# Output products of three recurrence tiles move from VectorE to GpSimd in a two-layer vision tower

## What was changed

The products by C of tiles 6, 8 and 9 are made by GpSimd, from a copy of C in SBUF (`c_sb`) that ScalarE makes of the last two groups' C banks, one copy behind the dA of tile 6 and one behind that of tile 9. GpSimd makes the product of tile 6 ahead of the input of tile 10, that of tile 8 ahead of the input of tile 11, and that of tile 9 last. TensorE sums in a new order (`SUMMED`), 7 before 6 and 10 before 9. There are eight `hs` buffers in place of six. B of groups 2 and 3 is spread ahead of the sums of tiles 1 and 2 (before: behind those of tiles 1 and 4), and ScalarE copies it behind the dA of tiles 4 and 5 (before: of tiles 4 and 7).

```diff
+POOLED = (6, 8, 9)
+SUMMED = (0, 1, 2, 3, 4, 5, 7, 6, 8, 10, 9, 11)
...
-        HS = 6
+        HS = 8
...
+        c_sb = [early[:, n * SG * T:(n + 1) * SG * T] for n in range(2)]
...
+        c_copied, pooled = signal("c_copied"), signal("pooled")
...
+        def by_vector(n):
+            return sum(m not in POOLED for m in range(n + 1))
...
             def sum_states(n):
                 g, c = divmod(n, CH)
-                pe.wait_ge(hc_ready, n + 1)
+                if n in POOLED:
+                    pe.wait_ge(pooled, POOLED.index(n) + 1)
+                else:
+                    pe.wait_ge(hc_ready, by_vector(n))
                 for j in range(SG):
                     if n == TILES - 1 and j == SG // 2:
-                        pe.wait_ge(hc_ready, TILES + 1)
+                        pe.wait_ge(hc_ready, by_vector(n) + 1)
 
                     ins = mm(YS[c], ident, hs[n % HS][:, j * T:(j + 1) * T], g == 0 and j == 0 and c != 1,
-                             n in (TILES - 2, TILES - 1) and j == SG - 1)
+                             n in SUMMED[-2:] and j == SG - 1)
                 ins.then_inc(y_sum, 1)
...
-            for n in range(TILES):
+            for n in SUMMED:
+                if n in (1, 2):
+                    pe.wait_ge(b_copied[n], 1)
+                    spread(n + 1, 0)
                 sum_states(n)
                 g = n // CH
-                if n % CH == 1 and 0 < g + 1 < GROUPS - 1:
-                    pe.wait_ge(b_copied[g + 1], 1)
-                    spread(g + 2, 0)
                 if n % CH == CH - 1 and g + 2 < GROUPS:
                     spread(g + 2, 1)
...
                 if n == 2:
                     copy_b(1)
-                elif n > CH and n % CH == 1 and n // CH + 1 < GROUPS:
-                    copy_b(n // CH + 1)
+                if n == 4:
+                    copy_b(2)
+                if n == 5:
+                    copy_b(3)
+                if n in (6, 9):
+                    g = n // 3
+                    act.wait_ge(c_mm, g + 1)
+                    act.activation(c_sb[g % 2][:, :], CS[g % 2][:, :], ACT.Copy).then_inc(c_copied, 1)
...
-                if 0 < n <= LAG:
+                if 0 < n <= LAG and n - 1 not in POOLED:
                     state_out(n - 1)
                 if n >= LAG:
                     state_out(n)
...
+            def pooled_out(n):
+
+                g = n // CH
+                pool.wait_ge(c_copied, g - 1)
+                pool.wait_ge(scanned, n + 1)
+                G.tensor_tensor(hs[n % HS][:, :], hs[n % HS][:, :], c_sb[g % 2][:, :], ALU.mult).then_inc(pooled, 1)
+
             for n in range(1, TILES):
                 g, c = divmod(n, CH)
+                if n >= 10:
+                    pooled_out(POOLED[n - 10])
...
+            pooled_out(POOLED[2])
```

## The program it belongs to

```python
Bm = softmax(xp[..., :D_STATE]); Cm = xp[..., D_STATE:2 * D_STATE]
delta = softplus(xp[..., 2 * D_STATE:] @ W_dt + b_dt)
def step(h, t):
    dt, Bt, Ct, ut = t
    dA = jnp.exp(dt[:, :, None] * A)
    h = dA * h + dt[:, :, None] * Bt[:, None, :] * ut[:, :, None]
    y = jnp.einsum('bs,bds->bd', Ct, h)
    return (h, y)
y = y * silu(z)
return y @ W_out
```

## The kernel as it stood

| | before |
|---|---|
| median of the timed runs (lowest to highest) | 139.18 us (138.35 to 141.5) |
| the profiled execution's time | 139.11 us |
| its span on the slowest core | 137.1 us |
| spans of the 8 cores | 135.0 to 137.1 us |
| busy share of the span: TensorE, VectorE, ScalarE, GpSimd | 90%, 48%, 42%, 17% |
| where the recurrence lies in the span | about 94 to 117 us |

### One profiled run, no edit

How to read it: one execution, slowest core, us unless ns; L and a number is a source line. 1 busy time by engine, 2 the same in 40 slices (tenths; PEclk the granted TensorE clock), 3 DMA queues, 4 the chain that set the end, 5 groups by cost and what they waited for, 6 DMA issues and landing times.

```text
span 137.1 us, 2703 instructions; the slowest of 8 cores (135.0 to 137.1 us)
## 1 busy us (share of the span) xinstructions
PE 123.8 (90%) x1063; PEld 96.3 (70%) x1063; DVE 65.7 (48%) x183; ACT 58.2 (42%) x172; POOL 23.8 (17%) x35
## 2 busy tenths in 40 slices
PE   7999979979998999999999998999987968799870
PEld 3344447836775589899999994898676756589750
DVE  0048834432363561111020123549999999457581
ACT  3044312641433259540905800499978874011200
POOL 1010104401300500000000001001899640100001
PEclk9999999999999999999999999999999999999998
DMA  4899999999999999999962000000000000000000
GB/s 105 182 285 326 289 238 305 222 269 398 266 344 329 336 349 311 278 222 201 236 163 76 0 5 0 0 0 0 5 0 0 2 0 2 0 5 0 0 0 29
DMA packets 5566, 19.80 MB, mean 144 GB/s; under 512 B 1161, under 2 KB 1810, under 8 KB 5042
## 3 DMA queue, kind: packets, MB, share of 16 engines
q1 hardware_dynamic: 5554, 19.63, 50.9%
HBM read 19.53 MB, written 0.10 MB: 143 GB/s over the span
## 4 chain that ended last, share of the span: by engine, by line
PE 44%; DVE 17%; issue 15%; DMA 10%; ACT 6%; SPq 4%; POOL 2%; POOLq 0%; DVEq 0%; ACTq 0%
PE mid L360 26%; PE bank L360 17%; DMA late<-in_tok_w 10%; DVE w L1260 9%; DVE w L1272 3%; SPq L321 2%; POOL rstd L1359 1%; ACT early L858 1%; POOL w L1408 1%; ACT L917 1%; ACT mid L954 1%; DVE w L1204 1%; ACT w L915 1%; PE bank L370 1%; SPq L320 1%
## 5 line engine op out<-in xcount | busy, mean ns | idle before, releaser
L360 PE MATMUL mid<-w,he 128*128 128x192 f32 x96 | 16.1, 326 | 0.0
L360 PE MATMUL bank<-h2T,w 128*128 128x128 f32 (+1 forms) x96 | 16.0, 280 | 0.0
L360 PE MATMUL mid<-h2T,w 128*128 128x128 f32 (+1 forms) x96 | 15.8, 283 | 0.0
L360 PE MATMUL mid<-const-bfloat16-1.0 128*128 128x512 bf16 x48 | 14.9, 438 | 0.8 <-PEq L1511 0.8
L360 PEld LDWEIGHTS mid<-w,he 128*128 128x128 f32 x96 | 15.5, 190 | 0.0
L1260 DVE TENSOR_TENSOR_SCAN w<-mid,w 128x512 f32<-128x512 f32 x12 | 14.6, 1218 | 0.6 <-ACT mid L954 0.3
L954 ACT ACTIVATE mid<-w,decay 128x120 f32<-128x120 f32 x48 | 14.4, 350 | 0.9 <-DVE w L1260 0.9
L1191 DVE SCALAR_TENSOR_TENSOR acc<-mid,cw,acc 128x192 f32<-128x192 f32 x8 | 3.3, 418 | 23.5 <-PE mid L360 23.5
L1359 POOL TENSOR_TENSOR rstd<-mv,half_neg 128x1 f32<-128x1 f32 x4 | 2.2, 547 | 68.5 <-DVE mv L1056 68.5
L360 PEld LDWEIGHTS bank<-h2T,w 128*128 128x128 f32 (+1 forms) x96 | 13.1, 189 | 0.5
L360 PEld LDWEIGHTS mid<-h2T,w 128*128 128x128 f32 (+1 forms) x96 | 13.0, 189 | 0.7 <-issue 0.2
(11 more groups left out here) (249 smaller groups left out, 195.5 us busy)
## 6 DMA issues: line engine op xcount, KB each, us to landing
w<-in_w SPq DMA_DIRECT2D x4, 1152.0 KB, 27.0
w<-in_w1a SPq DMA_DIRECT2D x4, 768.0 KB, 23.2
late<-in_tok_w SPq DMA_DIRECT2D x6, 480.0 KB, 9.5
w<-in_w1b SPq DMA_DIRECT2D x4, 384.0 KB, 23.9
qkv_w<-in_qkv SPq DMA_DIRECT2D x2, 432.0 KB, 16.7
late<-in_f SPq DMA_DIRECT2D x2, 432.0 KB, 21.1
f_w<-in_f SPq DMA_DIRECT2D x1, 864.0 KB, 20.3
xdt_wT<-in_xdt_wT SPq DMA_DIRECT2D x1, 576.0 KB, 14.0
```

Of the source, the lines that this page charges most:

```text
L360: return nc.tensor.matmul(o, l, r, start=first, stop=last)
```

## Timing with the edit

Run time went down by 1.5%.

The kernel after takes 136.91 us (median of 4 runs, 136.71 to 137.34), beside 139.11 us for the kernel before. The ratio is 0.9854, with a 95% interval of 0.9825 to 0.9884: faster by 1.5%, about 2.0 us. A second timing on another occasion gave a ratio of 0.986 (0.9823 to 0.9897).

What follows compares the result with a forecast made beforehand. VectorE sets the recurrence's pace, busy 7.87 of 8.00 us. Three products give 1.8 us, less 0.5 for scan 10's wait and 0.3 for crowded sums: about 1.0 us gained, 138.2 us, range 137.2 to 139.6.

Steps and rivals of the forecast that it cites:

- A product on VectorE costs the chain 0.6 us, three are worth 1.8 us.: VectorE's chain in the recurrence: a product ahead of a scan costs about 0.6 us, three at most 1.8 us.
- Nothing else is gained on VectorE.: VectorE's chain: only the three products gain, at most 1.8 us; earlier B is credited only with ending GpSimd's 1.50 us wait.
- Scan 10 waits 0.5 us for its dA behind the copy of C.: ScalarE: the copy of C, about 0.6 us, stands ahead of tile 10's dA, so scan 10 waits some 0.5 us.
- The sums of tiles 10 and 9 crowd the last one and lose 0.3 us.: TensorE at the recurrence's end: at about 1 us per sum, tiles 10 and 9 close before the last lose 0.3 us.
- GpSimd as the way to a slower kernel: GpSimd needs about 1.9 us per operation, tile 9's product comes after 115 us: 139.9 us; slower by over 2%: 0.05.
- GpSimd and VectorE did not collide at SBUF.: Part of the slower case: GpSimd meeting VectorE at SBUF, or reading two full operands, needs about 1.9 us.

## Review

### Why the prediction missed

The forecast was 138.2 us with a range of 137.2 to 139.6; 136.9 us were measured. The direction and the main mechanism were right; the sum of the gain failed: 1.0 us forecast, 1.50 us measured in the stretch it spoke of, and about 2 us in the whole time. It put at nothing the late dA that the earlier B repairs (0.30 us measured), it took the wait of scan 10 behind the copy of C as 0.5 us where 0.25 were measured, and it put at nothing what changed outside the recurrence, where about 0.5 us more were gained (the interval of the ratio allows 1.6 to 2.4 us in all), whose cause, or whether it is chance, stays open.

The main cause of the measured gain is that VectorE, which has no gaps in the recurrence, loses three products of 0.60 us each from the path to the last scan, and that the earlier B lets GpSimd make them without holding the inputs up. With the earlier B alone, a core gained 0.29 us from the first scan to its last instruction; with the products alone 0.17 us; with both 1.50 us (42.97 to 41.47).

Term by term:

- *A product on VectorE costs the chain 0.6 us, three are worth 1.8 us.* Right, by luck in part. Scans with a product between them start 1.71 us apart, without one 1.11 us: 0.60 us each. The forecast worked its price out from two wrong figures that cancelled. The 1.86 us from scan 7 to scan 8 held a wait of 0.15 us for the dA of tile 8, and scans in a row were taken as 1.25 us apart, where the trace after shows 1.11 for scans that do not need each other's result.
- *Nothing else is gained on VectorE.* The forecast gave the earlier B no price on this side, and this step failed. ScalarE had stood still for 1.01 us ahead of each of two copies of B, until TensorE had spread B, and the dA of tiles 5 and 8 came 0.15 us late each. With the early B alone this came back (0.29 us in all). It could be read before the change: scan 4 to scan 5 and scan 7 to scan 8 took 1.86 us, the other steps between scans 2 and 10 took 1.72.
- *Scan 10 waits 0.5 us for its dA behind the copy of C.* Right in its cause, twice too large. Moving that copy behind the dA of tile 10 gave 0.25 us back. ScalarE was ahead at this point: the dA of tile 9 was ready at 108.30 us and scan 9 could begin only at 108.66, so that only part of the copy reached VectorE. The copy itself takes 0.52 us on the chain where its recorded duration is 0.57, and four Exp take 1.11 where it is 1.22: the next instruction starts before the record ends.
- *The sums of tiles 10 and 9 crowd the last one and lose 0.3 us.* Right in its cause, 0.20 us in place of 0.3. The step from scan 11 to the output projection went from 2.72 to 2.92 us, and with the product of tile 9 back on VectorE the last sum starts without this delay.
- *Left out:* VectorE's product of tile 10 now follows its own scan with no other product between them, and must wait for the scan's end. It starts 1.25 us after the scan in place of 1.13 after an unrelated one, so that only 0.45 of 0.60 us was saved in that step.

The sum with the measured sizes: 1.80 + 0.30 - 0.25 - 0.15 - 0.20 = 1.50 us. Had it stood so, the forecast would have been 137.7 us, inside the range that was given. Of the 0.8 us from there to 136.9, about 0.5 are what the ratio of 0.9854 (2.0 us) holds beyond the 1.50. They lie outside the stretch from the first scan to the last instruction and stay open; in a second timing they were 0.4. The rest, about 0.3 by difference, lies within the scatter of the three runs of before (138.35 to 141.5) that the forecast started from. A range that ended at 137.2 allowed for neither.

*GpSimd as the way to a slower kernel* did not come: its products took 1.30 to 1.34 us, in place of the 1.9 us that this way assumed and that no run shows, against 1.28 to 1.35 for the inputs, and the last was ready 19.1 us behind the first scan, before TensorE wanted it at about 19.7. The Trainium skill, "GPSIMD Engine Reference", section 3.1, puts two-input elementwise operations at a floor set by two operands sharing one read port, whatever the loop; this trace agrees as far as a broadcast operand costs the same as a plain one. But the reserve is thin: with B spread as late as before and the products moved, the input of tile 9 came 1.7 us later, GpSimd's chain set the end and 1.33 of the 1.50 us were lost.

*GpSimd and VectorE did not collide at SBUF.* GpSimd was busy for all of the 8.00 us from 101.26 to 109.26 us, and VectorE's scans in the recurrence took 1.20 to 1.22 us and its products 0.66 to 0.69, as before. The Trainium skill, "SBUF — State Buffer", section "SBUF: two separate sides", has the port pair shared by the two engines held against GpSimd by a VectorE operation with two SBUF inputs or in a two-port mode. The trace agrees as far as it goes, since no VectorE operation here is of that kind: the scan reads one operand from SBUF and dA from PSUM, the product one from SBUF and C from PSUM.

### What to carry to other kernels

When work moves from a full engine to one with gaps, follow the receiver's queue to its last deadline: GpSimd had the time only because B came earlier and let it start 1.7 us sooner, and either half of the change alone gained less than a fifth. Read the pace of the full engine step by step, not as one average: two steps out of line (1.86 us among 1.72) showed a second, small wait that the same change removed. Take the cost of a removed operation from the distance of starts in the trace, with and without it between its neighbours, and put a small copy on the helper engine behind whatever the full engine waits for next (0.25 us here).

### What the runs showed of the hardware

Two scans of different tiles in a row start 1.11 us apart, although each has a duration of 1.22 us; an operation that needs the scan's result starts 1.25 us after the scan does. GpSimd's elementwise operations on 128x512 float32 follow every 1.22 to 1.25 us, with recorded durations of 1.26 to 1.35.

With only the products moved, TensorE's granted clock fell on two of the eight cores (cores 2 and 5) during the recurrence, and the output projection came 23.46 us behind the first scan there, 22.76 to 22.81 on the others, which had the full clock there. Busy time by stretch of that kernel, core 5 and then core 4 (stretch, length, busy us of PE, PEld, DVE, ACT and POOL with their instructions, granted TensorE clock, DMA share, GB/s):

```profile
108.00:109.00 1.00, 0.00 (x0) 0.00 (x0) 0.92 (x1) 1.00 (x4) 1.00 (x2) 1.00 0.00 0
109.00:110.00 1.00, 0.06 (x1) 0.06 (x1) 1.00 (x3) 1.00 (x4) 1.00 (x2) 1.00 0.00 0
...
111.00:114.00 3.00, 3.00 (x16) 3.00 (x16) 2.60 (x4) 2.92 (x6) 3.00 (x3) 0.50 0.00 0
```

```profile
108.00:109.00 1.00, 0.10 (x1) 0.00 (x0) 0.78 (x1) 1.00 (x5) 1.00 (x2) 1.00 0.00 0
109.00:110.00 1.00, 0.00 (x0) 0.00 (x0) 1.00 (x3) 1.00 (x4) 1.00 (x2) 1.00 0.00 0
...
111.00:114.00 3.00, 3.00 (x27) 2.81 (x25) 2.61 (x4) 2.78 (x6) 3.00 (x3) 1.00 0.00 0
```

Both cores run the same program, and on both TensorE did nothing for nearly 2 us from 108 us on. On core 5 the clock then went to half (0.50, the 1.2 GHz level) from 111 to 114 us, where TensorE issued 16 matmuls in place of 27, and that core ended 0.65 us later. In the kernel after, where the longest idle time of TensorE between sums is 1.23 us, the clock was 1.00 through the recurrence on all eight cores. That idle time caused the fall is argued from these rows, not shown, and they do not say why only two of the eight cores fell.
